# Front and back stages of the second layer overlapped across batches, and the stores of the step rows moved to SyncE and into the block loop

## The diff under test

In both front stages the natural rows (`dtf[0]`: dt, B, C for two directions) are stored by SyncE, two blocks at a time, and GpSimd stores only those of `dtf[1]` at the end of a batch. The spare entries of the scratch tensors are filled by four copies from HBM to HBM at the start of the last batch, where seven stores from SBUF stood at its end.

In the second front stage `xp` is doubled and the batch loop unrolled. The statistics, the group sums, the reciprocal root, the normalised image and its borders for batch b+1 are done inside batch b: the statistics and the two small steps of VectorE stand between taps 20, 26 and 30, and the borders after tap 36.

The second back stage is a new function, `back_second`, also unrolled. The direction sum, centring, scaling and gating of batch b+1 stand after taps 2, 5, 10 and 13 of batch b on VectorE, with the matching products between TensorE's four tap products; `pad` is doubled; and TensorE takes 18 of the 36 taps of one more half image (`rout01`) over from VectorE. The loads follow. The old function `back_phase` goes. In the diff below, `gn.vector` is split into `vector_stats`, `vector_var` and `vector_shift`; `mean_sum`, `var_sum`, `project` and `squeeze` hold the products that stood in `back_phase`, `direction_sum`, `centre`, `scale` and `gate_product` its steps on VectorE.

```diff
@@ -900,8 +912,8 @@
             NW = 12
             w_steps = 9 + 1
         else:
-            xp = sb("xp", [C, XP * XP])
-            xpv = square(xp[:, :], XP)
...
@@ -911,7 +923,7 @@
             pool_sum = sb("pool_sum", [C, 3])
             unused = sb("unused", [C, 3, L])
             padded = sem("padded")
-            LOW_AT = 20
+            LOW_AT, VAR_AT, SHIFT_AT = 20, 26, 30
...
                                 sp.wait_ge(s12_drained, b * NJ + jj * 2 + u + 3)
                                 sp.dma_start(dram["s12"][ds(b * C, C), ds((jj * 2 + u) * MM, MM)], s12[u][:, :]).then_inc(sent[u], 16)
+                        sp.wait_ge(rows_out, b * NJ * 2 + jj * 4 + 6)
+                        for d in range(2):
+                            r = d * NXD
+                            at = ds(b * 4 + d, 1)
+                            two = ds(jj * 2 * MM, 2 * MM)
+                            sp.dma_start(dram["dt"][at, :, two].rearrange("a r n -> (a r) n"), dtf[0][r:r + RK, two]).then_inc(rows_sent, 16)
+                            for name, q in (("b", RK), ("c", RK + NS)):
...
                             pool.wait_ge(xn_done, b + 1)
                         pool.dma_start(xt[:, :], dram["x"][ds((b + 1) * C, C), :]).then_inc(x_loaded, 16)
+                    if not more:
+
+                        pool.dma_start(dram["xc"][2 * B], dram["xc"][1]).then_inc(stored, 16)
+                        pool.dma_start(dram["dt"][4 * B:4 * B + 3], dram["dt"][0:3]).then_inc(stored, 16)
...
-                    for o in range(2):
-                        for d in range(2):
-                            r = d * NXD
-                            at = ds(b * 4 + (o * 2 + d), 1)
...
+                    for d in range(2):
+                        r = d * NXD
+                        at = ds(b * 4 + (2 + d), 1)
+                        pool.dma_start(dram["dt"][at].rearrange("a r n -> (a r) n"), dtf[1][r:r + RK, :]).then_inc(stored, 16)
+                        for name, q in (("b", RK), ("c", RK + NS)):
+                            pool.dma_start(dram[name][at].rearrange("a r n -> (a r) n"), dtf[1][r + q:r + q + NS, :]).then_inc(stored, 16)
+                    pool.wait_ge(rows_sent, (b + 1) * (16 * NROW))
+                    pool.wait_ge(stored, (b + 1) * (16 * NST) + (0 if more else 16 * 4))
                     pool.sem_inc(flushed, 1)
 
                 pool.dma_start(xt[:, :], dram["x"][0:C, :]).then_inc(x_loaded, 16)
...
@@ -1027,6 +1057,9 @@
                             cn.tensor_mean(pe, [band[:, 0, k * MM:(k + 1) * MM]])
                             cn.tensor_var(pe, b * 2 + k)
                         band_product(1, 0, 7)
+                        if b + 1 < B:
+                            pe.wait_ge(band_out, b * 6 + 3)
+                            gn.tensor(pe, b + 1)
...
+                def normalise(b):
                     gn.scalar(act, b, EPS)
+                    xin = xpv[b % 2][:, 2:2 + XW, 2:2 + XW]
+                    act.activation(xin, square(xt[:, :], XW), ACT.Identity, bias=gn.shift[:, 0:1], scale=gn.rstd[:, 0:1]).then_inc(xn_done, 1)
...
@@ -1094,6 +1135,8 @@
                                            bias=lnwb[:, 1:2], scale=lnwb[:, 0:1]).then_inc(h_ready, 1)
                         act.wait_ge(band_filled, b * 3 + 3)
                         act.activation(band[:, 1, 0:MM], ps[0:C, 7, :], ACT.Copy).then_inc(band_out, 1)
+                        if b + 1 < B:
+                            normalise(b + 1)
...
+                def borders(b):
+
+                    xv = xpv[b % 2]
+                    dve.wait_ge(xn_done, b + 1)
+                    for to, frm in [(1, 3), (0, 4), (XP - 2, XP - 4), (XP - 1, XP - 5)]:
+                        dve.tensor_copy(xv[:, 2:2 + XW, to:to + 1], xv[:, 2:2 + XW, frm:frm + 1]).then_inc(padded, 1)
...
                         band_taps(0, LOW_AT)
...
-                        band_taps(LOW_AT, 36)
+                        if b + 1 < B:
+                            dve.wait_ge(x_loaded, b * 16 + 32)
+                            gn.vector_stats(dve, b + 1)
+                        band_taps(LOW_AT, VAR_AT)
+                        if b + 1 < B:
+                            gn.vector_var(dve, b + 1)
+                        band_taps(VAR_AT, SHIFT_AT)
+                        if b + 1 < B:
+                            gn.vector_shift(dve, b + 1)
+                        band_taps(SHIFT_AT, 36)
+                        if b + 1 < B:
+                            borders(b + 1)
...
+def back_second(nc, tag, W, dram):
...
+    HALF_TAPS = 18
+    SUM_AT, CENTRE_AT, SCALE_AT, GATE_AT = 2, 5, 10, 13
...
+                for n in range(1, B):
+                    sp.wait_ge(acc_step, 4 * n)
+                    load_rows(n)
+                    for u in range(2):
+                        sp.wait_ge(gate_done[u], 2 * n)
+                    load_gate(n)
+                    sp.wait_ge(se_sum, 2 * n)
+                    sp.wait_ge(scaled, 3 * n)
+                    load_high(n)
+                    if n > 1:
+                        sp.wait_ge(out_sent, 16 * (n - 1))
+                        load_xres(n - 1)
+                sp.wait_ge(out_sent, 16 * (B - 1))
+                load_xres(B - 1)
...
+                def excite(b):
+                    pe.wait_ge(se_act, 4 * b + 1)
+                    for s in range(3):
+                        last = pe.matmul(ps[0:C, 7, s:s + 1], se2[:, s, :], hid[:, :], start=True, stop=True)
+                    last.then_inc(se_sum, 1)
+
+                def rec_product(b, px, k, i0):
+                    if k == 0 and px == 0:
+                        pe.wait_ge(scaled, 3 * b + 3)
+                        pe.wait_ge(chunk_out, 2 * b + 2)
+                    if b > 0:
+                        pe.wait_ge(rec_add, NADD * (b - 1) + px * 2 + k + 1)
+                    for i in range(i0, 36):
+                        last = pe.matmul(ps[0:C, px * 2 + k, :], diag[:, px * 36 + i, :], rec_src(b, 0, px, i, 16 * k, 16),
+                                         start=(i == i0), stop=(i == 35))
+                    last.then_inc(rec_filled, 1)
+
+                mean_sum(0)
+                squeeze(0)
+                var_sum(0)
+                excite(0)
+                project(0)
+                pe.wait_ge(diag_done, 72)
+                for b in range(B):
+                    more = b + 1 < B
+                    rec_product(b, 0, 0, 0)
+                    if more:
+                        mean_sum(b + 1)
+                        squeeze(b + 1)
+                    rec_product(b, 0, 1, 0)
+                    if more:
+                        var_sum(b + 1)
+                        excite(b + 1)
+                    rec_product(b, 1, 0, 0)
+                    if more:
+                        project(b + 1)
+                    rec_product(b, 1, 1, HALF_TAPS)
...
+                act.wait_ge(cleared, 2)
+                for b in range(B):
+                    for u in range(2):
+                        cn[u].scalar_square(act, b)
+                    for u in range(2):
+                        cn[u].scalar_rstd(act, b)
+                    act.wait_ge(se_sum, 2 * b + 1)
+                    act.activation(hid[:, :], ps[0:18, 6, 0:1], ACT.Relu, bias=se1b[:, 0:1], scale=1.0 / L).then_inc(se_act, 1)
...
+                    act.wait_ge(se_sum, 2 * b + 2)
+                    for s in range(3):
+                        act.activation(attn[:, s:s + 1], ps[0:C, 7, s:s + 1], ACT.Sigmoid, bias=se2b[:, s:s + 1]).then_inc(se_act, 1)
+                    if b > 1:
+                        act.wait_ge(rec_add, NADD * (b - 1))
+                    act.wait_ge(se_act, 4 * b + 4)
+                    for s in range(3):
+                        act.activation(padv[b % 2][1 + s][:, 1:1 + W, 1:1 + W], square(high[:, s, :], W), ACT.Copy, scale=attn[:, s:s + 1]).then_inc(scaled, 1)
+                    for u in range(2):
+                        act.wait_ge(projected[u], b + 1)
+                        act.activation(padv[b % 2][0][:, 1 + RJ * u:1 + RJ * (u + 1), 1:1 + W],
...
+                direction_sum(0)
+                for px in range(2):
+                    for i in range(36):
+                        s, t, _, _ = rec_tap(0, px, i)
+                        dve.tensor_scalar(diag[:, px * 36 + i, :], ident[:, :], rec[:, s, t:t + 1], None, ALU.mult).then_inc(diag_done, 1)
+                    if px == 0:
+                        centre(0)
+                scale(0)
+                gate_product(0)
+                for b in range(B):
+                    more = b + 1 < B
+                    dve.wait_ge(scaled, 3 * b + 3)
+                    if b > 0:
+                        wait_alone(dve, rec_add, NADD * b, mark)
+                    dve.wait_ge(chunk_out, 2 * b + 2)
+                    for i in range(36):
+                        for n, (py, px, at, nrows, count) in enumerate(((1, 0, 0, W, 36), (1, 1, 0, W, 36), (0, 1, 16, 16, HALF_TAPS))):
```

(91 more changed lines are left out.)

475 lines of the change are left out of this document (168 added, 307 removed).

## The computation

```python
x = x + _L0_conv_ref(_gn(x), ...)      # layer 0, D = 192 inner channels, L = 64*64
x = x + _L1_conv_ref(_gn(x), ...)      # layer 1, wavelets, D = 192, L = 32*32
t = _to_tokens(x)
t = t + _L2_attn_ref(_ln_t(t), ...); t = t + _L2_ffn_ref(_ln_t(t), ...)
t = t + _L3_attn_ref(_ln_t(t), ...); t = t + _L3_ffn_ref(_ln_t(t), ...)

# layer 1:
xp = jnp.pad(x, ((0, 0), (0, 0), (PAD, PAD), (PAD, PAD)), mode='reflect')
x_dwt = jax.lax.conv_general_dilated(xp, dec_filters, (2, 2), 'VALID', feature_group_count=C, ...)   # 6x6 taps, 4 bands
x_ll = _layernorm(x_ll, ln_w, ln_b)
x_ll = _ss2d(x_ll, ...)      # conv, silu, dt/B/C rows in 4 orders, scan, norm, gate, projection
pooled = x_high.mean((2, 3))
attn = jax.nn.sigmoid(jax.nn.relu(pooled @ se_w1.T + se_b1) @ se_w2.T + se_b2)
x_high = x_high * attn[:, :, None, None]
x_rec = jax.lax.conv_general_dilated(x_rec_in, rec_w, (1, 1), [(pp, pp), (pp, pp)], lhs_dilation=(2, 2), ...)   # 36 taps for each parity of row and column
```

## Where the time went without the edit

| | before |
|---|---|
| time, median of 3 runs | 9261.08 us (9249.57 to 9261.73) |
| profiled execution | 9267.25 us, span 9265.7 us |
| PE busy | 8124.9 us (88%) |
| DVE busy | 7673.9 us (83%) |
| ACT busy | 6522.1 us (70%) |
| POOL busy | 5478.1 us (59%) |
| first front stage, 0 to 943 us | PE busy 801, DVE 768 us |
| second front stage, 5850 to 6583 us | PE busy 599, DVE 489 us |
| second back stage, 7822 to 8441 us | PE busy 452, DVE 521 us |

### Profiler output for the unedited kernel

How to read it: one execution, slowest core, us unless ns; L and a number is a source line. 1 busy time by engine, 2 the same in 40 slices (tenths; PEclk the granted TensorE clock), 3 DMA queues, 4 the chain that set the end, 5 groups by cost and what they waited for, 6 DMA issues and landing times. The chain is left out here.

```text
span 9265.7 us, 123688 instructions
## 1 busy us (share of the span) xinstructions
PE 8124.9 (88%) x33788; PEld 3694.1 (40%) x33788; DVE 7673.9 (83%) x6133; ACT 6522.1 (70%) x11656; POOL 5478.1 (59%) x3094
## 2 busy tenths in 40 slices
PE   8998699999999999999999977788699997867777
PEld 2332344444444444444444432233244443322332
DVE  8887499999999999999999978767399997886555
ACT  2221699999999999999999975211399997012555
POOL 2322499999999999999999970010298896000000
PEclk9999799999999999999999998899799998877777
DMA  1322366565565565566565579210265566110000
GB/s 49 83 77 74 97 152 146 142 159 140 144 159 137 148 156 144 142 154 151 137 156 146 141 169 232 53 50 18 65 153 143 147 147 160 32 48 25 14 16 12
DMA packets 377945, 1046.05 MB, mean 113 GB/s; under 512 B 90652, under 2 KB 93885, under 8 KB 372747
## 3 DMA queue, kind: packets, MB, share of 16 engines
q1 hardware_dynamic: 367884, 977.54, 42.6%
q0 software_dynamic: 8672, 58.64, 2.4%
q10 hardware_dynamic: 896, 4.72, 0.2%
HBM read 815.13 MB, written 225.53 MB: 112 GB/s over the span
## 5 line engine op out<-in xcount | busy, mean ns | idle before, releaser
L682 POOL TENSOR_TENSOR scan_hc<-scan_h,scan_crep 128x1024 f32<-128x1024 f32 x1920 | 4515.7, 2374 | 108.6 <-DVE scan_h L640 93.9
L640 DVE TENSOR_TENSOR_SCAN scan_h<-scan_dA,scan_carry,scan_ps_b 128x1024 f32<-128x1024 f32 x1536 | 3518.4, 2334 | 250.8 <-PE scan_ps_b L348 111.3
L531 ACT ACTIVATE scan_outer<-scan_duT,scan_bT 128x192 f32<-128x192 f32 x6452 | 2459.2, 465 | 0.1
L485 ACT ACTIVATE scan_dA<-scan_drep,scan_rates 128x1024 f32<-128x1024 f32 x1928 | 2235.5, 1160 | 55.7 <-DVE scan_h L640 44.5
L356 PE MATMUL scan_ps_y<-scan_hc,scan_sel 128*64 128x512 f32 x7720 | 2103.8, 624 | 0.0
L348 PEld LDWEIGHTS scan_ps_b<-scan_ident,scan_outer 128*128 128x128 f32 x9632 | 1058.3, 143 | 838.5 <-issue 432.7
L348 PE MATMUL scan_ps_b<-scan_ident,scan_outer 128*128 128x128 f32 x9632 | 1326.6, 281 | 64.9 <-DVE scan_h L640 42.5
L632 DVE TENSOR_TENSOR scan_ps_b<-scan_ps_b,scan_brep 128x1024 f32<-128x1024 f32 x720 | 875.4, 1216 | 202.6 <-PE scan_ps_b L348 201.2
L640 DVE TENSOR_TENSOR_SCAN scan_h<-scan_dA,scan_ps_b 128x1024 f32<-128x1024 f32 x384 | 858.2, 2274 | 102.4 <-PE scan_ps_b L348 96.9
L973 POOL COPY front_xct<-front_xcn 96x512 f32 (+1 forms) x80 | 223.2, 2861 | 1144.1 <-ACT front_xcn L1105 1144.1
L348 PEld LDWEIGHTS scan_ps_b<-scan_ident,scan_duT 128*128 128x128 f32 x5760 | 636.7, 142 | 480.9 <-DVE scan_h L640 253.4
(11 more groups left out here) (224 smaller groups left out, 8334.0 us busy)
## 6 DMA issues: line engine op xcount, KB each, us to landing
scan_crep<-scratch_c SPq DMA_DIRECT2D x1296, 256.0 KB, 4.3
scan_drep<-scratch_delta SPq DMA_DIRECT2D x492, 256.0 KB, 7.8
scan_brep<-scratch_b SPq DMA_DIRECT2D x488, 256.0 KB, 5.4
scratch_y<-scan_ysb SPq DMA_DIRECT2D x164, 384.0 KB, 4.4
scan_xu<-scratch_xc SPq DMA_DIRECT2D x84, 512.0 KB, 8.9
scratch_delta<-scan_ex SPq DMA_DIRECT2D x84, 512.0 KB, 5.6
scan_ysb<-scratch_y SPq DMA_DIRECT2D x80, 384.0 KB, 10.9
scan_xu<-scratch_xc SPq DMA_DIRECT2D x168, 128.0 KB, 9.2
```

Of the source, the lines that this page charges most:

```text
L485: act.activation(dA[:, i % ARING, :], drep[parity][g][:, :], ACT.Exp, scale=rates[parity][:, col:col + 1]).then_inc(exp_done, 1)
L531: last = act.activation(outer[(parity + p) % 2][:, blk, :, n, :], duT[parity][:, blk, :, 0, :], ACT.Copy, scale=bT[parity][:, blk, col:col ...
L640: dve.tensor_tensor_scan(h[:, i % HRING, step], dA[:, i % ARING, step], ps_b[:, i % 2, step], start, ALU.mult, ALU.add).then_inc(scan_done, 1)
L682: pool.tensor_tensor(hc[:, i % CRING, :], h[:, i % HRING, :], crep[slot(pair)][:, :], ALU.mult).then_inc(prod_done, 1)
```

## A guess before measuring

Waits at the two barriers and between batches were to shrink in three stages (about 943, 733 and 619 us), scans and tokens unchanged. 30 + 7 + 16 + 12 = 65 us off gave 9196 us, range 9165 to 9226 us.

## Measured

The edit saved 0.9% of the run time.

| | before | after |
|---|---|---|
| time, median | 9256.48 us (4 runs, 9249.57 to 9261.73) | 9172.58 us (4 runs, 9168.21 to 9181.33) |
| ratio | | 0.991, 95% interval 0.9894 to 0.9925 |
| span of the profiled run | 9265.7 us | 9170.2 us |

The account below looks back on a forecast made before the run.

Parts of the forecast that it names:

- The end of the first front stage: Barrier behind the first front stage, where GpSimd waits 51.9 us: 5.5 of 9.9 MB leave the tail, saving about 30 us.
- The end of the second front stage: Barrier behind the second front stage, where GpSimd waits 13.6 us: fewer bytes in the tail save about 7 us.
- The stores inside the first stage cost nothing: First front stage: the stores inside it run beside VectorE's taps and add no time.
- The second front stage: Second front stage: TensorE's 12.8 us wait goes, some comes back; batch period 162.6 us for 168.1, 16 us over three boundaries.
- The second back stage: Second back stage: VectorE waits some 25 us at scaling, 5 at centring; about 147 us a batch for 150.1, 12 us in all.
- The way to the other side: Back-stage products: interrupted TensorE stays at half clock, each taking twice its 32 us; ends near 9340 us; chance of slower 0.02.

## Review

### Why the prediction was right, and which terms were off

The forecast was 9196 us (9165 to 9226), faster; the kernel took 9172.6 us (ratio 0.991, 0.9894 to 0.9925). The sum was 65 us: 30 for the end of the first front stage, 7 for the end of the second, 16 for the overlap of the second front stage and 12 for the second back stage. By stages, the first front stage gave 28.0 us where 30 were forecast, the second front stage 25.3 for 23, and the second back stage 23.8 for 12.

**Main cause.** The gain is three separate savings of nearly equal size and no single one. Fewer bytes land while the first front stage waits at its end; TensorE no longer waits 12.8 us for each padded image of the second front stage; and the second back stage starts its taps earlier and has shorter batches. With the store changes alone the kernel took 9222.7 us for 9257.4, with the overlapped second front stage alone 9242.6, with the new second back stage alone 9234.1. The three differences, 34.7, 14.8 and 23.3 us, add to 72.8 us, beside 84 us for all; their intervals (about 9 to 12 us to each side) are wider than what is left over.

**The end of the first front stage (30 us): right.** Nothing computes while the last stores land. From the start of VectorE's last tap to the first instruction of the scan it took 64.9 us before and 33.0 us after, 31.9 us less. The forecast scaled the wait by the bytes that leave the end, and the split bears that out: moving only the filling (4.2 MB) to the start of the last batch gave 25.2 us, moving the rows as well (1.25 MB) another 7.1 us, each within about 3 us. Issuing fewer stores is not the cause there: by their number the filling would have given half.

**The end of the second front stage (7 us): the number right by luck, the mechanism wrong.** Behind ScalarE's last rows the next stage came 7.0 us sooner (16.7 us for 23.6). The forecast took this, by the bytes, off GpSimd's wait of 13.6 us at the barrier. That wait stayed, at 13.4 us. What went is the time in which GpSimd issues stores, about 0.5 us each: 9.7 us before and 3.0 us after, with thirteen stores fewer. With only the filling moved, seven stores fewer, the next stage came 3.7 us sooner, which fits the number of stores (3.5 us) and not their bytes (5.0 us).

**The stores inside the first stage cost nothing: true within the scatter.** The last tap of VectorE started at 877.9 us before and 881.8 after, but also at 882.2 and 880.3 us in kernels whose first stage was unchanged. A cost of up to some 4 us can't be told from this scatter.

**The second front stage (16 us over three batch boundaries): right, a little low.** The forecast had TensorE's 12.8 us wait vanish and part of it come back, 162.6 us a batch for 168.1. Its own terms (12.8 us off, 4.6 and 3.6 us back) give 163.5 us, so the sum was 0.9 us off. The stage without its shorter end gave 18.3 us in the changed kernel and 19.6 us with this overlap alone. The periods in the changed kernel were 157.7, 163.4 and 164.0 us. The first is short because no earlier batch's bands are leaving: VectorE then still has 10.3 us to spare at the centring. In the other two, two misses cancel. VectorE may not write the band tile until its store has landed, waits 23.8 us for that and reaches the centring 6.7 us late where 3.6 was forecast, and TensorE waits 8.1 us where it waited 1.8. But TensorE's first 144 instructions, which no longer stand behind a wait, took 66.1 us for 69.2: before, behind the wait of 12.8 us, the granted clock was 0.50 for their first 6 us, its half level (1.2 of 2.4 GHz), where it is 1.00 after.

**The second back stage (12 us): the waits right, the size too small by half.** The stage gave 23.8 us (22.2 alone). The forecast named what eats the overlap: VectorE would stand at the scaling of the next batch by 25 us and at its centring by 5 us, because it reaches them before TensorE has passed its second product. Measured were 21.6 us (19.0 and 2.6) and 10.2 us (9.8 and 0.4). The mis-sized terms are the periods, which were 147.6, 145.4 and 146.1 us where 147 was forecast (11.5 us over three instead of 9), and the rest, for which the forecast left 3 us: the taps of the first batch began 7.8 us earlier, and the last batch was 4.4 us shorter by the taps that TensorE took over. The proof that the waits cost this is the run with the centring, the scaling and the gating of the next batch put 3, 10 and 9 taps later: 9124.8 us, 47.8 us below the changed kernel, with the wait of 19.0 us gone and a period of 127 to 132 us. So some 48 us that the overlap could have given were lost by its placement. How much of the 11.5 us is the overlap and how much the 18 taps that went to TensorE, no run separates. In the overlapped batches those taps would all stand on VectorE behind the scaling, where it waits for no other engine (from there to the next batch's first tap it is 72 us), and add 12 us a batch (18 of 0.66 us, an estimate from the trace). Had they stayed there, the period would be 157 to 160 us by that estimate, above the 150.1 us of before; so the shorter period is not shown to come from the overlap as it was placed.

In those waits at the scaling, three loads of an activation table stand between TensorE's variance and the second root, 1.28 us each (the first at 7871.76 us, between a logarithm and its exponential). The Trainium skill, page "ScalarE: Activation LUTs", section "What ACT_TABLE_LOAD costs", gives about 1283 ns for the load of any set; the trace agrees, with a mean of 1283 ns in the 17 loads of that stage. The same page, section "Table sets: the hidden batching unit", counts one load for a logarithm and an exponential, as one set holds both; in this trace the back stage loads between the two in three of its four batches, and the front stage, which loads that set by name right ahead of its channel norm, has none between them.

**What was not forecast.** 18.4 us of the difference of the two profiled runs lie in stages with the same code. The forecast rightly left them at zero: over seven kernels they move by 6 to 15 us in both directions, and the medians differ by 84 us, not by the 95.5 us of the two spans. What makes the token stage take 818 or 819 us in two kernels and 824 us in five was not found.

**The way to the other side** was that TensorE would stay at the half clock because of its interruptions. It did not: in the three overlapped batches of the second back stage the granted clock was 0.91 to 0.92 (0.84 before), and each product of 72 instructions took 31.1 us. It did fall to the half level in the waits: behind a wait of 4.9 us a product took 33.3 us, and behind the wait of 15.5 us at a batch's end the first 26 instructions took 13.8 us, where 0.43 us each make 11.2 us.

### What to carry to other kernels

Filling and other stores that no later step of the same stage reads belong ahead of the last batch. Where much data is left to land at a barrier, its bytes are paid, here 25 us for 4.2 MB; where little is left, in the second front stage, it was the issuing of the stores, 0.5 us each. A wait that keeps its length, 13.4 us for 13.6, tells the second case. When a step of the next batch is put between the instructions of this one, place it behind the moment at which the other engines have its input, read from their timeline, and not evenly among the taps; VectorE, which takes its instructions in order, came 19 us early and lost all of it, and putting three pieces 3 to 10 taps later gave 48 us. Judge such a change stage by stage from the trace, and compare stages with unchanged code to know the scatter.

### What the runs showed of the hardware that was not expected

Small stores by SyncE were slow to issue at a time when large stores were landing: one of `dt` takes 0.28 to 0.34 us at 104 us, in the first pair of blocks, and 1.7 to 3.4 us at the end of the first front stage, and those of `c` up to 4.1 us there for 0.32. That it is the large stores that slow them is read from their coming together, and no run separates it.

```profile
889.48 1.74 SPq L976 DMA_DIRECT2D scratch_dt<-front_dtf  x1
891.50 1.92 SPq L978 DMA_DIRECT2D scratch_b<-front_dtf  x1
893.61 4.14 SPq L978 DMA_DIRECT2D scratch_c<-front_dtf  x1
898.11 3.41 SPq L976 DMA_DIRECT2D scratch_dt<-front_dtf  x1
```

The last of the six was issued at 906.1 us, 9 us before the next stage began, so the rows that were moved out of GpSimd's hands end in the same tail. The second thing is the scatter of unchanged stages, 6 us and more; for the token stage it has two values, 818 to 819 and 824 us, and the cause stays open.
